# Attention in a hybrid layer: scores made twice, the second time with keys on the partitions, in place of transposed probabilities

### Which function is being tuned?

```python
x = x + attn_a(layernorm(x))     # attention over the 16 heads of one token, head width 8
x = x + ffn(layernorm(x))
x = x + attn_b(layernorm(x))     # causal linear attention over buckets of 64 tokens
x = x + ffn(layernorm(x))

def ffn(x):                      # 8 heads of width 64, top 3 of 8 gates for each token
    s = sigmoid(x @ Ws);  scores = s where it is among the top 3, else 0
    q, k, v = x @ Wq, x @ Wkv    # split into heads
    attn = softmax((q * 64 ** -0.5) @ k.T);  out = attn @ v
    proj = out @ Wo + bo         # one projection for each head
    return sum over heads of proj * scores
```

### What does the change do?

The scores of a unit are made as before, but seven units ahead, and ScalarE takes their exponential in place, for the row sums alone. The scores are made a second time with 128 keys on the partitions and 512 queries along the bank, and the exponential of that goes straight to `probs_t`; a unit is now one head and 128 of its keys there. The negated maximum of each query comes in as two more rows of the padded product: `neg_step` splits a head's maxima into a high and a low part, a DMA copies each as one row of 512 into `q_rows`, and `k_last` holds ones in these two rows for keys. `neg_max` holds four queries of a partition side by side, so queries are taken four apart. Rows are held for four heads instead of two pairs, the low part of the keys is copied too, and the slots of the smaller tasks are set anew. The start makes the queries and keys of a second pair of heads ahead.

```diff
+    RING = 4
+    LOOK = 7
-        k_lo = sb("k_lo", [P, 2, T], fp32r)
-        q_rows = sb("q_rows", [P, 2, 2, 2, T], fp32r)
-        k_twice = sb("k_twice", [P, 2, 2, T], fp32r)
+        k_lo = sb("k_lo", [P, T], fp32r)
+        q_rows = sb("q_rows", [P, RING, 2, T], fp32r)
+        k_twice = sb("k_twice", [P, RING, T], fp32r)
+        k_last = sb("k_last", [P, RING, T], fp32r)
+        neg_rows = sb("neg_rows", [P, RING, 2, NT], fp32r)
-        probs = sb("probs", [P, 4, T])
...
+        def every_fourth(ap, t):
+            return ap.rearrange("p (q t) -> p t q", t=NT)[:, t, :]
...
+            def tiles_free(n, h):
+                if n is not FIRST or h > RING - 1:
+                    sp.wait_ge(turned_ready, n * UNITS + (NT * (h - RING) + NT))
+            def clear_neg(h):
+                other = HALVES[1 - h % 2].start
+                sp.dma_start(q_rows[other:other + 2, h % RING, 1, :].bitcast(fp32),
+                             q_rows[other + 2:other + 4, h % RING, 1, :].bitcast(fp32))\
+                    .then_inc(rows_placed[h % RING], 16)
...
+            def place_neg(n, h):
+                other = HALVES[1 - h % 2].start
+                sp.wait_ge(neg_ready, n * FH + (h + 1))
+                for k in range(2):
+                    sp.dma_start(q_rows[other + k:other + k + 1, h % RING, 1, :].bitcast(fp32),
+                                 neg_rows[:, h % RING, k, :].bitcast(fp32)).then_inc(neg_placed[h % RING], 16)
+            def place_pair(n, p):
+                h = 2 * p
+                tiles_free(n, h)
+                clear_neg(h)
+                sp.wait_ge(qk_hi_ready, n * 2 * NP + (2 * p + 1))
+                place_q_hi(h)
+                sp.wait_ge(qk_lo_ready, n * 2 * NP + (2 * p + 1))
+                place_q_lo(h)
+                if p:
+                    place_neg(n, h - 2)
+                elif n is not FIRST:
+                    place_neg(n - 1, FH - 2)
...
+                tiles_free(n, h + 1)
+                clear_neg(h + 1)
+                place_q_hi(h + 1)
+                place_q_lo(h + 1)
+                place_k_hi(h + 1)
+                place_k_lo(h + 1)
+                if p:
+                    place_neg(n, h - 1)
+                elif n is not FIRST:
+                    place_neg(n - 1, FH - 1)
...
-            def exp_step(n, u):
+            def sum_step(n, u):
                 act.wait_ge(max_ready, n * UNITS + (u + 1))
-                nc.scalar.activation(probs[:, u % 4, :], scores[u % 3][:, :], ACT.Exp,
+                nc.scalar.activation(scores[u % 3][:, :], scores[u % 3][:, :], ACT.Exp,
                                      bias=neg_max[:, u:u + 1], accum_out=row_sum[:, u:u + 1]).then_inc(exp_done, 1)
...
-                                     turned[u % 2][:, :].rearrange("p (c q) -> p c q", c=NT), ACT.Copy)\
-                    .then_inc(moved, 1)
+                h, c = u // NT, u % NT
+                nc.scalar.activation(probs_t[:, h % 4, c, :], turned[u % 2][:, :], ACT.Exp).then_inc(moved, 1)
...
+            def neg_step(n, h):
+                mine, hi, lo = neg_max[:, NT * h:NT * (h + 1)], neg_rows[:, h % RING, 0, :], neg_rows[:, h % RING, 1, :]
+                dve.wait_ge(max_ready, n * UNITS + NT * (h + 1))
+                if n is not FIRST or h > RING - 1:
+                    dve.wait_ge(neg_placed[h % RING], head_uses(n, h - RING) * NEG_ROWS)
+                nc.vector.tensor_copy(hi, mine).then_inc(neg_hi_done, 1)
+                dve.wait_ge(neg_hi_done, n * FH + (h + 1))
+                nc.vector.tensor_tensor(lo, mine, hi.bitcast(fp32), ALU.subtract).then_inc(neg_ready, 1)
...
             def scores_step(n, u):
-                nc.tensor.matmul(dst, q_rows[:, p % 2, a, 1, q], k_lo[:, p % 2, :], start=True, stop=False)
-                nc.tensor.matmul(dst, q_rows[:, p % 2, a, 0, q], k_twice[:, p % 2, a, :],
+                if u >= 3:
+                    pe.wait_ge(exp_done, n * UNITS + (u - 2))
...
+                nc.tensor.matmul(dst, every_fourth(q_rows[:, h % RING, 1, :], t), k_last[:, h % RING, :],
+                                 start=True, stop=False)
+                nc.tensor.matmul(dst, every_fourth(q_rows[:, h % RING, 0, :], t), k_twice[:, h % RING, :],
                                  start=False, stop=True).then_inc(scores_ready, 1)
-            def turn_step(phase, n, u):
-                pe.wait_ge(exp_done, n * UNITS + (u + 1))
-                for c in range(NT):
-                    last = nc.tensor.transpose(tile_of(turned[u % 2], c), probs[:, u % 4, c * P:(c + 1) * P],
-                                               ident[:, :])
-                last.then_inc(turned_ready, 1)
+            def turned_step(n, u):
+                h, c = u // NT, u % NT
+                if c == 0:
+                    pe.wait_ge(neg_placed[h % RING], head_uses(n, h) * NEG_ROWS)
+                if n is not FIRST or u > 1:
+                    pe.wait_ge(moved, n * UNITS + (u - 1))
+                dst = turned[u % 2][:, :]
+                nc.tensor.matmul(dst, tile_of(k_last[:, h % RING, :], c), q_rows[:, h % RING, 1, :],
+                                 start=True, stop=False)
+                nc.tensor.matmul(dst, tile_of(k_twice[:, h % RING, :], c), q_rows[:, h % RING, 0, :],
+                                 start=False, stop=True).then_inc(turned_ready, 1)
...
             def period(phase, n, layer, m):
                 for u in range(UNITS):
-                    if u + 2 < UNITS:
-                        scores_step(n, u + 2)
                     if u in MISC_SLOTS and runs(phase, MISC_SLOTS[u]):
                         misc_step(phase, n, MISC_SLOTS[u])
-                    turn_step(phase, n, u)
-                    if u + 2 >= UNITS and phase != "last":
-                        scores_step(n + 1, u + 2 - UNITS)
+                    if u + LOOK < UNITS:
+                        scores_step(n, u + LOOK)
+                    elif phase != "last":
+                        scores_step(n + 1, u + LOOK - UNITS)
+                    turned_step(n, u)
```

More of the change, by code:

```diff
@@ L138, in bass_hybrid_attention_ffn_kernel @@
         a_prod = sb("a_prod", [P, 2, AH * AH * AD])
-        a_own = probs[:, :, :].rearrange("p a t -> p (a t)")
+        a_own = probs_t[:, 3, :, :].rearrange("p c t -> p (c t)")
         a_s = sb("a_s", [P, NT * AH, AH])
@@ L185, in bass_hybrid_attention_ffn_kernel @@
         qk_lo_ready = sem("qk_lo_ready")
-        rows_placed = [sem("rows_placed0"), sem("rows_placed1")]
+        rows_placed = [sem(f"rows_placed{i}") for i in range(RING)]
+        neg_hi_done = sem("neg_hi_done")
+        neg_ready = sem("neg_ready")
+        neg_placed = [sem(f"neg_placed{i}") for i in range(RING)]
         pads_done = sem("pads_done")
+        k_cleared = sem("k_cleared")
         v_ready = sem("v_ready")
@@ L237, in bass_hybrid_attention_ffn_kernel @@
         LAST = PERIODS - 1
[L238 to L241, removed]
+        HEAD_ROWS = 6 * 16
+        NEG_ROWS = 2 * 16
+        MISC_SLOTS = {2: "q2", 4: "scale3-", 5: "k2", 7: "v0", 8: "v1", 9: "v2", 10: "v3", 11: "q3",
+                      13: "k3", 14: "scale0", 16: "xt+", 17: "gate_t", 18: "q0+", 20: "scale1", 21: "k0+",
+                      23: "logits+", 25: "q1+", 28: "scale2", 29: "k1+"}
         PV_SLOTS = {PAIR * p + s: (f"{p - 1}" if p else f"{NP - 1}-", cs)
@@ L247, in bass_hybrid_attention_ffn_kernel @@
         WO_ADD = 15
-        GATE_SLOTS = (4, 7)
-        NORM_SLOT, XN_SLOT = 10, 14
+        GATE_SLOTS = (2, 5)
+        NORM_SLOT, XN_SLOT = 3, 7
         SIDE_NORM, SIDE_XN, SIDE_XT, SIDE_QKV = 1, 3, 4, (5, 7, 9, 11)
@@ L255, in bass_hybrid_attention_ffn_kernel @@
         A_NORMALISE, A_OT, A_FC, A_ADD = 27, 29, 31, 31
-        B_MAX, B_EXP, B_SOFTMAX, B_QT = 13, 12, 14, 16
+        B_MAX, B_EXP, B_SOFTMAX, B_QT = 12, 13, 14, 16
         B_CTX, B_SUM, B_ATT, B_OUT = (18, 21, 23), (19, 21, 23), (25, 26), (25, 27)
@@ L290, in misc_number, with head_uses @@
             return n * whole + (shift + before_it)
+        def head_uses(n, h):
+            return n * (FH // RING) + (h // RING + 1)
         def misc_read(n, task):
@@ L309, in misc_before @@
                 return None
-            return misc_read(n - 1, ORDER["start" if phase == "first" else "loop"][-1])
+            return misc_read(n - 1, ORDER[{"first": "start", "tail": "last"}.get(phase, "loop")][-1])
         def pool_tiles(phase):
@@ L376, in side_seq @@
             return m if layer == "a" else m + B
-        LOW, HIGH = slice(0, FD), slice(FD, 2 * FD)
+        HALVES = (slice(0, FD), slice(FD, 2 * FD))
+        FIRST = 0
         block = ctx.enter_context(nc.Block())
+        def every_fourth(ap, t):
+            return ap.rearrange("p (q t) -> p t q", t=NT)[:, t, :]
         def tile_of(ap, t, w=P):
@@ L421, in _ @@
             sp.dma_start(wo[:, :, :], f_wo.rearrange("(p a) d c -> (a d) p c", a=2)).then_inc(loaded_f, 16)
-            sp.wait_ge(pads_done, 3)
```

(146 more changed lines are left out.)

10 lines of the change are left out of this document (4 added, 6 removed).

### What does the profiler show before the change?

The page is one execution under the profiler, slowest core; times in us unless marked ns, Lnnn a source line. Parts: engine busy times, 40 slices in busy tenths (PEclk is TensorE's granted clock), DMA queues, the critical chain, the costliest instruction groups (busy, mean ns, idle before and its releaser), DMA issues.

```text
span 1266.6 us, 21241 instructions
## 1 busy us (share of the span) xinstructions
PE 1118.8 (88%) x6552; PEld 783.9 (62%) x6552; DVE 889.5 (70%) x1662; ACT 842.5 (67%) x1989; POOL 441.2 (35%) x280
## 2 busy tenths in 40 slices
PE   2126899898999989899999999999999999999997
PEld 1124567566656756666676666766676676667674
DVE  6997988979788888975665566665655665565542
ACT  1104777676767777686776768677777777677774
POOL 7662847657473756711111111111111111111100
PEclk7556999999999999999999999999999999999999
DMA  3003323232333223223332333233332322333330
GB/s 116 0 0 84 84 61 81 68 83 50 74 83 83 66 58 83 66 65 78 84 72 58 77 83 77 56 83 91 76 70 70 83 72 60 91 84 92 84 92 9
DMA packets 56942, 90.07 MB, mean 71 GB/s; under 512 B 8648, under 2 KB 14800, under 8 KB 56912
## 3 DMA queue, kind: packets, MB, share of 16 engines
q1 hardware_dynamic: 56912, 89.70, 30.2%
HBM read 3.68 MB, written 2.10 MB: 5 GB/s over the span
## 4 chain that ended last, share of the span: by engine, by line
PE 67%; DVE 19%; ACT 6%; issue 6%; DVEq 0%; DMA 0%; POOL 0%; SPq 0%; ACTq 0%; POOLq 0%
PE heads_out L1279 17%; PE turned L1261 13%; PE scores L1253 8%; PE scores L1254 7%; DVE s_o L953 4%; PE misc L1207 4%; PE misc L1209 3%; PE misc L1208 3%; PE side L1315 3%; DVE neg_max L865 3%; ACT probs L659 3%; DVE a_s L918 2%; DVE f_xn L812 2%; PE side L1292 2%; PE misc L1231 1%
## 5 line engine op out<-in xcount | busy, mean ns | idle before, releaser
L865 DVE TENSOR_REDUCE neg_max<-scores 128x1 f32<-128x512 f32 x512 | 347.4, 681 | 268.4 <-PE scores L1254 267.5
L659 ACT ACTIVATE probs<-scores,neg_max 128x512 f32<-128x512 f32 x512 | 355.8, 695 | 101.3 <-DVE neg_max L865 99.5
L665 ACT ACTIVATE probs_t<-turned 128x512 f32<-128x512 f32 x512 | 308.1, 602 | 146.2 <-PE turned L1261 145.0
L1261 PE MATMUL turned<-ident,probs 128*128 128x128 f32 x2048 | 309.7, 274 | 16.1 <-ACT probs L659 15.7
L1261 PEld LDWEIGHTS turned<-ident,probs 128*128 128x128 f32 x2048 | 248.1, 141 | 80.5 <-ACT probs L659 31.6
L1253 PE MATMUL scores<-k_lo,q_rows 128*128 128x512 f32 x512 | 256.5, 501 | 5.8 <-DMA k_twice<-k_hi 5.8
L1279 PE MATMUL heads_out<-probs_t,v_sb 128*64 128x512 f32 x1024 | 236.7, 605 | 0.7 <-ACT probs_t L665 0.7
L531 POOL TENSOR_TENSOR scale_w<-gate,recip 128x512 f32<-128x512 f32 x64 | 67.1, 1048 | 423.6 <-DVE recip L870 423.6
L1254 PE MATMUL scores<-k_twice,q_rows 128*128 128x512 f32 x512 | 203.5, 398 | 0.0
L1279 PEld LDWEIGHTS heads_out<-probs_t,v_sb 128*64 128x64 f32 x1024 | 68.4, 138 | 128.8 <-issue 127.9
L404 POOL TENSOR_TENSOR a_prod<-a_p,s_qkv 128x2048 f32<-128x2048 f32 x27 | 124.7, 4617 | 57.5 <-ACT a_p L685 27.2
(11 more groups left out here) (149 smaller groups left out, 1507.5 us busy)
## 6 DMA issues: line engine op xcount, KB each, us to landing
q_rows<-q_hi SPq DMA_DIRECT2D x128, 256.0 KB, 3.8
k_twice<-k_hi SPq DMA_DIRECT2D x256, 128.0 KB, 2.9
q_rows<-q_lo SPq DMA_DIRECT2D x128, 128.0 KB, 3.7
out_dram<-x_all SPq DMA_DIRECT2D x8, 256.0 KB, 2.4
probs_t<-in_L_ffn_Wkv_dram SPq DMA_DIRECT2D x1, 512.0 KB
x_all<-in_L_attn_a_x_dram SPq DMA_DIRECT2D x1, 256.0 KB, 2.7
probs_t<-in_L_ffn_Wq_dram SPq DMA_DIRECT2D x1, 256.0 KB
wo<-in_L_ffn_Wo_dram SPq DMA_DIRECT2D x1, 256.0 KB
```

The source lines that it names most:

```text
L659: nc.scalar.activation(probs[:, u % 4, :], scores[u % 3][:, :], ACT.Exp, bias=neg_max[:, u:u + 1], accum_out=row_sum[:, u:u + 1]).then_inc ...
L665: nc.scalar.activation(probs_t[:, h % 4, :, t * P:(t + 1) * P], turned[u % 2][:, :].rearrange("p (c q) -> p c q", c=NT), ACT.Copy)\
L865: nc.vector.tensor_reduce(neg_max[:, u:u + 1], scores[u % 3][:, :], AX.X, ALU.max, negate=True)\
L1261: last = nc.tensor.transpose(tile_of(turned[u % 2], c), probs[:, u % 4, c * P:(c + 1) * P], ident[:, :])
```

### How long did it take before?

| | |
|---|---|
| time, median of 3 | 1266.92 us |
| profiled execution, its own time | 1268.3 us |
| its span in the trace | 1266.6 us |
| busy: TensorE, its weight loads | 1118.8 us (88%), 783.9 us (62%) |
| busy: VectorE, ScalarE, GpSimd | 889.5 us (70%), 842.5 us (67%), 441.2 us (35%) |
| DMA queue of the row copies | 30.2% of 16 engines |

### What did the forecast say?

The prediction took TensorE to set the end in the steady part, with gaps behind fresh exponentials. Winning 68 us of gaps less about 10 us of added work gave about 58 us less: 1209 us, between 1155 and 1270 us.

### What happened to the run time?

The kernel now needs 20.8% more time.

The changed kernel takes 1528.55 us, the median of four runs (1528.01 to 1532.0), against 1266.9 us: 1.2075 times the time before, 95% interval 1.2054 to 1.2096. It is 262 us slower where 58 us less were forecast, far outside the range.

The account below looks back on a forecast made before the run.

Parts of the forecast that it names:

- the gain of 58 us that was forecast: Whole kernel: 68 us of gaps won behind the start, less 10 us of added TensorE work, giving 1209 us.
- TensorE swaps equal work: TensorE, each unit: two new products cost 0.46 us against 0.44 us for four transposes; over 512 units about 10 us more.
- The copies of rows leave little slack: DMA queue's short copies of rows: little slack, so only 6% of the chain's 9.2% was counted as won.
- two thirds of the gain: Share of the chain's 9.2% counted as won: 6%, or 68 us over the 1140 us behind the start.
- VectorE gets two small operations a head: VectorE, each head: two small operations added by the change, with no time put on them.
- The strongest way to the other side: First product's strided weight loads double to 0.38 us; 1024 loads add 0.15 us each, about 1360 us; chance 0.15.
- The chain's 9.2% of issue and exponential: Steady part, 650 to 1150 us: issue 5.9% and exponential 3.3%, 6.7 us a period, where transposes wait for their exponential.

### Why was the prediction wrong?

The change made the kernel 262 us slower, 1528.55 against 1266.9 us, by three causes outside the arithmetic. The largest is a loop over the DMA queue, 101 us: with two sets of query and key parts, so that ScalarE need not wait for the last rows to land, the kernel took 1427.57 us. VectorE's small operations, moved and added so that they meet GpSimd's products, cost 87 to 94 us: with the old slots for layernorm and gate and with reductions in place of a cast and a subtraction it took 1435.0 us. Operands four apart cost 44 us: without them it took 1484.32 us. All three taken away leave 1295.94 us, so about 233 of the 262 us are accounted for. That kernel is still 29 us slower than the one before, so the gain of 58 us that was forecast was not there either.

- *TensorE swaps equal work: two products of 0.23 us for transposes of 0.44 us.* Right. The chain after shows 0.23 us for each of the four products of a unit in a stretch at the full clock. ScalarE's two passes stayed too, 0.667 and 0.598 us.
- *The copies of rows leave little slack.* This was said, but only as a reason to count two thirds of the gain, and no time was put on it. That is the step that cost most. The order of the waits could have been laid out from the diff: the product of an old head, six copies of an odd head, their landing, then ScalarE's copy of the next queries, at the head of an engine that works in order. The chain after shows it end to end: 0.6 to 0.7 us for each issue, 3.1 us for the last to land, 7 us from 1089.7 to 1096.5 us.
- *VectorE gets two small operations a head.* Their work is small, 0.16 to 0.17 us each with GpSimd at rest, and their wait is not: 0.76 us for the cast in the periods beside the first attention, 3.48 us at the longest. That the diff also moves the layernorm from slots 10 and 14 to 3 and 7 was not weighed at all. Its scaling rose from a mean of 0.44 to 1.02 us. Two timeline rows of the change show the collision; the product on GpSimd began first, and both ended at 276.5 us:

```profile
271.88 4.58 POOL L420 TENSOR_TENSOR a_prod<-a_p,s_qkv 128x2048 f32<-128x2048 f32 x1 [0.83 <-DVE a_s L1010]
273.02 3.46 DVE L956 CAST neg_rows<-neg_max 128x4 fp32r<-128x4 f32 x1
```

  The Trainium skill gives the rule on the page "SBUF — State Buffer", section "Who interferes with whom": VectorE and GpSimd share one pair of SBUF ports, a copy, cast or `tensor_scalar` may want that pair and then waits out the whole instruction of the engine that has it, and on this chip a reduction never does. The runs agree on both: the cast at 3.46 us, the reductions in its place at 0.16 us throughout.
- *The strongest way to the other side: strided weight loads double to 0.38 us and add 150 us.* The direction was right and the size was not. The loads rose from 0.19 to 0.31 and 0.32 us, but most of that stays hidden: in the change, products with such loads still follow each other at 0.23 to 0.24 us in a full stretch, and stand at 0.35 to 0.36 us behind products of 128 columns, as at 1063.88 us. The Trainium skill's note on SBUF cachelines (page "SBUF — State Buffer", section "Door 1: The DMA port swizzle"), by which each access that crosses to a new line pays a penalty, agrees in direction. What the forecast left out were ScalarE's writes four apart, 1.08 us in place of 0.60, 64 times, and the gate's products of 8 columns, twelve of which took 2.74 us in place of 1.40. All strides together: 44 us.
- *The chain's 9.2% of issue and exponential are gaps of TensorE, waits for a fresh exponential, and two thirds of them go: 68 us.* Wrong, though hidden under the rest. The chain can run through ScalarE while TensorE works. From 650 to 1150 us of the kernel before, TensorE was busy 481.61 of 500 us (the first number behind the length), and of the 18.4 us that it stood 5.6 us were for an exponential, once a period:

```profile
650.00:1150.00 500.00, 481.61 (x2943) 344.67 (x2943) 304.70 (x692) 365.02 (x865) 79.61 (x111) 1.00 0.32 74
PE turned L1261 <- ACT probs L659: 5.6, 7, 0.8
```

  That is 0.8 us a period where 6.7 us were read, and the stretch from 904.80 to 908.27 us that was taken for such a gap holds 0.8 us of idle TensorE. Over the 1140 us behind the start it was busy 1077.84 us, so all its gaps together were 62 us, less than the 68 counted as won. With all three causes removed TensorE is busy 491.46 of the same 500 us, and the periods beside the second attention take 72.0 us against 72.6 before, a gain of 0.6 us where 4.4 (6% of 73) were counted. The chain of that best kernel, 800 to 880 us, looks as if the gaps were still there:

```profile
803.60 0.60 PE misc L1336 x4
804.39 0.33 issue
804.72 0.48 ACT scores L729
...
812.06 0.64 ACT v_sb L708
812.74 0.50 PE misc L1312
```

  From 803.6 to 812.7 us the chain runs through ScalarE and VectorE until a copy out of `misc` releases TensorE's next piece, but TensorE itself is busy 8.98 of these 9.14 us.

What stays open: the last 29 us. By the timelines some 3 us lie in each period beside the first attention (75.6 against 72.3 us) and about 10 us behind the last copy to `xt_hi` (104.2 against 93.6 us to the end of the span). Most of the 3 us is TensorE's own busy time: from 200 to 550 us it was busy 321.93 of 350 us at a granted clock of 0.97, against 323.80 at 1.00 before, which scaled to a period is an estimated 69.5 against 66.9 us. The queue is still close behind: the copies and their issue are 6% of that kernel's chain again, though TensorE stood only 5.9 us in all for a copy of `k_lo`. No run took these apart, nor how much of each of the three causes came through the lower clock.

### What carries over to other kernels?

When a change breaks a dependency, write down the new loop it closes, step by step with issue and landing times, above all where a buffer's reuse waits for the last of several DMA copies and the waiting engine works in order. A small VectorE operation is priced by what GpSimd does in that slot, not by its elements: look for SBUF casts and scalings beside long GpSimd products, and put a reduction there or move the slot. A piece of another engine in the chain is not idle time of the engine that sets the end: add up that engine's own idle time, and what it waited for, before counting a gap as a gain; 9.2% of the chain stood here for 3.7% of idle TensorE (18.4 of 500 us).

### What did the runs show of the hardware?

- A cast of 128 by 4 numbers took 0.17 us alone and up to 3.48 us beside a GpSimd product of 4.6 us, and a subtraction of two such operands 0.16 and up to 4.46 us; a reduction over the same numbers took 0.16 us in either case.
- Writing 512 numbers 16 bytes apart took ScalarE 1.08 us against 0.60 us; loading 128 weight columns 16 bytes apart took 0.31 us against 0.19 us.
- The granted clock in the periods beside the second attention was 0.96 after the change, 1.00 before. It was 1.00 from 1080 to 1085 us, TensorE then ran twelve products of 8 columns for the gate (1085.0 to 1087.7 us), and it was 0.61 from 1088 to 1092 us: mostly the lower of the two levels (1.2 and 2.4 GHz), with products 0.43 us apart in place of 0.23. The fall goes with the strides. With the loop gone and the strides kept, the twelve took 2.75 us and the clock of the 4 us behind them was 0.64 to 0.67 in seven such periods; with the strides gone and the loop kept, they took 1.40 us and it stayed at 1.00 in all seven. Which of the strided loads brings the fall was not tested.
